# Start of a three-layer interaction network: the loads of the second pair on another queue and at another time, and the rotations of the first pair ahead of those of the second

## The chip, the cores and the metric

One core of a Trainium2 chip. The metric is the device time of the kernel in microseconds, as the median of several runs. Engines: TensorE (PE; its weight loads are PEld), VectorE (DVE), ScalarE (ACT), GpSimd (POOL), and SyncE (SP), which here only issues DMAs and waits. ScalarE issues DMAs too. Everything is float32.

## What is computed

With x0 of shape (B, M, D) = (2048, 32, 16) and three weights W of shape (32, 32, 64), (32, 64, 64) and (32, 64, 64):

```python
xk = x0
for W in (W0, W1, W2):
    xk = relu(einsum('bmd,bhd,mhk->bkd', x0, xk, W))
    outs.append(sum(xk, axis=2))
y = concatenate(outs, axis=1)
```

Each layer is a matmul whose contraction runs over all pairs (m, h) of a row of x0 and a row of xk, with the columns (b, d).

## The kernel before, in words

**Columns and pairs.** The 32768 columns (b, d) are cut into 32 pairs of two blocks of 512 columns. A period of the schedule has two pairs, so there are 16 periods, and a last short one.

**Rotations.** The products x0[m] * xk[h] are made for 128 (m, h) combinations at a time. For that, `x0rot` holds x0 with its rows rotated: partition 32q + r of rotation a is row (r + 4a + q) mod 32. It is filled by DMA from `x0_twice`, a copy of x0 in DRAM with the rows written twice, so that a rotation is one window of 32 rows. SP makes that copy pair by pair (`make_twice`, L234), and each engine that loads from it waits for its semaphore `twice_made`. `load_group` (L221) loads one group of rotations for some of the four quarters q; the five groups are rotations (0,1), (2,3), (4), (5) and (6,7). `x0rot` has three slots: pair 0 in slot 0, pair 1 in slot 1, pair 2 in slot 2. Each group of each slot has a semaphore of its own, `x_landed`. `x0rep` is x0 four times over, without rotation.

**A stage.** A stage is one layer of one pair. For layers 1 and 2, VectorE makes five chunks of two rotations each (`zv`, L418: half 0 of xk with rotations 0 to 7, half 1 with 6 and 7), POOL three chunks (`zp`, L356: half 1 with rotations 0 to 5), and TensorE multiplies each chunk with its weights into `acc` (L651), in the order v0 g0 v1 v2 g1 v3 v4 g2, where v is a chunk of VectorE's and g one of POOL's. Each chunk is 8 matmuls in the trace. `zv` has three buffers, `zp` four, handed back by `zv_used` and `zp_used`. After a stage ScalarE applies the ReLU (`relu`, L496) and spreads the result over the 128 partitions for the next layer: eight copies to `half1`, eight to `xk0` (`fill`, L511), two to `xk1` (L540). VectorE sums the ReLU's output over d (`sum_over_d`, L382). A period runs stages 0 to 5; the layer and the pair of each are in `STAGES`. Stage 3 is layer 1 of the period's first pair, stage 4 layer 1 of its second, stage 5 layer 2 of the first.

**The first period** is written out by hand, in every engine's `first_period`, because layer 0 needs only five rotations (x0 times itself is symmetric; the weights of the two orders are added up by VectorE at L443, which sets `w0_summed`), and because the loads of `x0rot` would come too late for it. So TensorE makes the rotations of x0 itself: `turn(p, a)` (L669) multiplies rows of `x0rep` with a matrix of zeros and ones, `pick`, into one of three PSUM buffers (`TURN_BUF`: 0, 1, 2, 0 for pair 0; 1, 2, 0, 1, 0 for pair 1). VectorE's `first_unit(p, a)` (L435) multiplies that buffer with `x0rep` into half of a `zv` buffer, and TensorE's `unit(p, a)` (L676) multiplies the result with the weights of rotation a into `acc`. Unit (0,4) alone is made by POOL from a loaded rotation (L340). A turn waits until the last unit that read its PSUM buffer is made; a unit on VectorE waits until its `zv` buffer is free. After the last unit of pair 0, ScalarE applies the ReLU, and here TensorE spreads the result: `spread_half(1, ...)` (L685) gives `xk1`, which ScalarE copies to `half1` (L581) so that POOL can start stage 3, and `spread_half(0, ...)` gives `xk0` for VectorE's stage 3. The units of pair 1 use the same `acc`, and so follow the ReLU of pair 0.

**The order of the queues at the start.** Instructions of one engine run in the order in which they stand, DMA issues among them. ScalarE's: replicas and layer 0's weights, a wait for the first doubled copy, ten loads of pair 0 (quarters 2 and 3), a wait for the second doubled copy, four loads of pair 1 (groups 0 and 1, quarters 2 and 3), then `first_period`: wait for four units, ReLU of pair 0 (with the load of its activation table ahead of it), two loads of group 2, the copy to `half1`, four loads of groups 3 and 4, a wait for the units of pair 1, its ReLU, and the fills. SP's: the other halves of the same loads, with the doubled copies and the weights of layers 1 and 2 between them, then pair 2's replica and loads.

Of the kernel before, what the change touches and what calls it, by code (L numbers as in the profile page):

```python
# [21 lines left out]
Q = 4  # L22
# [5 lines left out]
A0 = 5  # L28
# [104 lines left out]
def build(nc, xt, w0, w0t, w1, w2, out):  # L133
# [7 lines left out]
    with ctx:  # L141
# [52 lines left out]
        def unit_made(eng, p, a):  # L194

            if (p, a) == (0, A0 - 1):
                eng.wait_ge(unit4_made, 1)
            elif a % 2 == 0 and a < A0 - 1:
                eng.wait_ge(half_made, 2 * p + a // 2 + 1)
            else:  # L200
                eng.wait_ge(zv_ready, 3 * p + a // 2 + 1)
# [14 lines left out]
        def load_group(eng, p, slot, g, qs=range(Q)):  # L216
            a0, na = LOADS[g][0], len(LOADS[g])
            for q in qs:
                window = twice[Q * a0 + q:Q * a0 + q + M, bass.ds(p * PAIRW, PAIRW)]
                src = bass.AP(tensor=window.tensor, offset=window.offset, ap=[[N, M], [Q * N, na], [1, PAIRW]])  # L220
                eng.dma_start(x0rot[M * q:M * q + M, slot, a0:a0 + na, :], src).then_inc(x_landed[slot][g], 16)  # L221
# [4 lines left out]
        @block.sync  # L226
        def _(sp):
            for _ in range(PER_TRIP):
                sp.sem_inc(rows_free, 1)

            def make_twice(p, u=None):
                cols = bass.ds((p if u is None else u * 6 + p) * PAIRW, PAIRW)
                for copy in range(2):
                    sp.dma_start(twice[M * copy:M * copy + M, cols], xt[:, cols]).then_inc(twice_made[p % 3], 16)  # L234

            def wait_twice(p, u=None):
                n = 32 * (p // 3 + 1)
                sp.wait_ge(twice_made[p % 3], n if u is None else u * 64 + n)

            load_rep(sp, 0, 0, range(2))  # L240
            make_twice(0)
            load_rep(sp, 1, 1, range(2))
            wait_twice(0)
            for g in (2, 0):
                load_group(sp, 0, 0, g, range(2))
            make_twice(1)
            sp.dma_start(w_sb[1][:], w1).then_inc(w12_landed[1], 16)
            for g in (1, 3, 4):
                load_group(sp, 0, 0, g, range(2))
            wait_twice(1)  # L250
            for g in range(len(LOADS)):
                load_group(sp, 1, 1, g, range(2))
            make_twice(2)
            sp.dma_start(w_sb[2][:], w2).then_inc(w12_landed[2], 16)
            make_twice(3)
            sp.wait_ge(xk0_ready[0], 1)
            load_rep(sp, 2, 0)
            wait_twice(2)
            for g in range(len(LOADS)):
                load_group(sp, 2, 2, g)  # L260
            make_twice(4)

            def next_pair(p, u=None):
                k, t = (5, (p - 3) // 2) if (p - 3) % 2 == 0 else (1, (p - 2) // 2)
                copied = When((p - 2) // 2, u).n(3, (p - 2) % 2 + 1)
                read_vec, read_pool = vec_made(When(t, u), k, VEC_CH), pool_made(When(t, u), k)

                sp.wait_ge(xk0_ready[0], copied)
                sp.sem_inc(gates_passed, 1)
                sp.wait_ge(zv_ready, read_vec)  # L270
                sp.sem_inc(gates_passed, 1)
                sp.wait_ge(zp_ready, read_pool)
                sp.sem_inc(gates_passed, 1)
                wait_twice(p, u)
                at = p if u is None else u * 6 + p
                load_rep(sp, at, p % 2)
                for g in range(len(LOADS)):
                    load_group(sp, at, p % NX, g)
                if u is not None or p + 2 < NPAIR:
                    make_twice(p + 2, u)  # L280

            def store_period(t, u=None):

                w = When(t, u)
                sp.wait_ge(rows_turned, w.n(1, 0))
                sp.sem_inc(gates_passed, 1)
                if u is not None or t > 1:
                    sp.wait_ge(out_stored, w.n(16 * 8, -16 * 8))
                    sp.sem_inc(rows_free, 1)
                for pair in (2 * t - 2, 2 * t - 1):  # L290
                    store(sp, pair, u, slice(0, 3), out_stored)

            next_pair(3)
            next_pair(4)
            next_pair(5)
            store_period(1)
            with sp.Fori(0, 4) as u:
                for i in range(6):
                    next_pair(6 + i, u)
                    if i % 2:  # L300
                        store_period(2 + i // 2, u)
            for p in range(30, NPAIR):
                next_pair(p)
            for t in range(14, NPERIOD):
                store_period(t)
            sp.wait_ge(rows_turned, NPERIOD + 1)
            store(sp, NPAIR - 2, None, slice(0, 3), end_stored)
            store(sp, NPAIR - 1, None, slice(0, 2), end_stored)
            sp.wait_ge(rows_turned, NPERIOD + 2)
            store(sp, NPAIR - 1, None, slice(2, 3), end_stored, range(2))  # L310
            sp.wait_ge(out_stored, 16 * 8 * (NPERIOD - 1))
            sp.wait_ge(end_stored, 16 * 12)
# [61 lines left out]
        def _(dve):  # L374
# [63 lines left out]
            def first_period():  # L438
                w = When(0)
                first_unit(0, 0)  # L440
                first_unit(0, 1)
                dve.wait_ge(w0_landed, 64)
                nc.vector.tensor_tensor(w0_sb[:], w0_sb[:], w0t_sb[:], ALU.add).then_inc(w0_summed, 1)  # L443
                first_unit(0, 2)
                first_unit(0, 3)
                first_unit(1, 0)
                first_unit(1, 1)
                sum_over_d(w, 0)
                for a in range(2, A0):
                    first_unit(1, a)  # L450
                for k in (3, 4, 5):
                    stage(w, k)
# [23 lines left out]
        def _(act):  # L476
# [94 lines left out]
            def first_period():  # L571

                act.wait_ge(zv_ready, len(VEC_CHUNKS0) - 1)
                act.wait_ge(unit4_made, 1)
                act.sem_inc(zv_ready, 1)  # L575
                act.sem_inc(xk0_ready[0], 1)
                relu(When(0), 0)
                load_group(act, 1, 1, 2, range(2, Q))
                act.wait_ge(xk1_ready, 1)
                for blk in range(2):  # L580
                    last = nc.scalar.copy(half1[:, 0, BLK * blk:BLK * blk + BLK], xk1[:, BLK * blk:BLK * blk + BLK])  # L581
                last.then_inc(half1_ready, 1)
                for g in (3, 4):
                    load_group(act, 1, 1, g, range(2, Q))
                act.wait_ge(zv_ready, 2 * len(VEC_CHUNKS0))
                act.sem_inc(xk0_ready[0], 1)
                rest(When(0))
# [19 lines left out]
            act.wait_ge(twice_made[0], 32)  # L607
            for g in (2, 0, 1, 3, 4):
                load_group(act, 0, 0, g, range(2, Q))
            act.wait_ge(twice_made[1], 32)  # L610
            for g in (0, 1):
                load_group(act, 1, 1, g, range(2, Q))
            first_period()
            with act.Fori(0, TRIPS) as u:  # L614
                for j in range(PER_TRIP):
# [12 lines left out]
        def _(pe):  # L628
# [68 lines left out]
            def first_period():  # L697
                w = When(0)
                warm()
                pe.wait_ge(pick_made, 7)  # L700
                turn(0, 0)
                turn(0, 1)
                pe.wait_ge(pick_made, 13)
                turn(0, 2)
                turn(0, 3)
                pe.wait_ge(w0_summed, 1)
                unit(0, 0)
                turn(1, 0)
                turn(1, 1)
                unit(0, 1)  # L710
                turn(1, 2)
                turn(1, 3)
                for a in (2, 3, 4):
                    unit(0, a)
                pe.wait_ge(pick_made, 16)
                turn(1, 4)
                pe.wait_ge(spread_made, 5)
                pe.wait_ge(act_ready[0], 1)
                unit_made(pe, 1, 1)
                spread_half(1, xk1, xk1_ready)  # L720
                unit_made(pe, 1, 3)
                spread_half(0, xk0[1], xk0_ready[1])
                for a in range(A0):
                    unit(1, a)
                pe.wait_ge(w12_landed[1], 16)
                stage(w, 3)
                stage(w, 4)
                pe.wait_ge(w12_landed[2], 16)
                stage(w, 5)
# [31 lines left out]
```

## Time and profile before

| what | value |
|---|---|
| time, median of 3 runs | 1050.23 us (1049.04 to 1050.53) |
| the profiled execution | 1051.06 us, span 1049.3 us |
| PE busy | 1036.3 us, 99% of the span |
| DVE busy | 947.8 us, 90% |
| POOL busy | 881.4 us, 84% |
| ACT busy | 764.2 us, 73% |
| DMA moved | 163.53 MB, mean 156 GB/s |

The times of the rows below are microseconds from the span's start. A row of the timeline gives start, length, engine, line, operation, output and inputs, the number of instructions merged into it, and in brackets the idle time ahead of it with what ended it. "SPq" and "ACTq" are DMA issues of SP's and ScalarE's sequencers. One `turn`, `unit` or `spread_half` is four matmuls in the trace.

### The profile page before, as it was taken

The numbers are of one execution on the slowest core, as the hardware profiler recorded it, in microseconds if no ns is written. First come the engines' busy times: TensorE is split into PE (matmuls) and PEld (weight loads), VectorE is DVE, ScalarE is ACT, GpSimd is POOL, SyncE is SP. The second block draws the span as 40 slices with busy tenths as digits, with TensorE's granted clock in tenths as the row PEclk, the third lists the DMA queues.
The fourth block names the chain that finished last, engine by engine and source line by source line (L and its number), as shares of the span: only waits on it lengthen the run. The fifth ranks groups of instructions, "written<-read, shape, count | busy, mean of one in ns | idle before, by whom it ended". The sixth has DMA issues, their size and how long they took to land.

```text
span 1049.3 us, 16517 instructions
## 1 busy us (share of the span) xinstructions
PE 1036.3 (99%) x4800; PEld 345.5 (33%) x4800; DVE 947.8 (90%) x535; ACT 764.2 (73%) x1293; POOL 881.4 (84%) x220
## 2 busy tenths in 40 slices
PE   7999999999999999999999999999999999999998
PEld 2333333333333333333333333333333333333332
DVE  4789898998989999899898998999899898998986
ACT  0677878777787787778778787777877778787782
POOL 3997978878987897978969788797888888789695
PEclk9999999999999999999999999999999999999999
DMA  9969397492966849479285884928859196692500
GB/s 271 280 168 233 71 213 173 109 235 55 218 156 138 190 100 233 112 168 219 69 190 128 205 181 98 224 67 195 191 130 234 48 227 135 158 217 62 123 1 8
DMA packets 67460, 163.53 MB, mean 156 GB/s; under 512 B 27936, under 2 KB 28192, under 8 KB 67360
## 3 DMA queue, kind: packets, MB, share of 16 engines
q1 hardware_dynamic: 65280, 157.34, 64.9%
q10 hardware_dynamic: 2080, 4.99, 1.6%
q8 instruction: 46, 0.75, 0.3%
q14 instruction: 54, 0.44, 0.2%
HBM read 160.69 MB, written 9.96 MB: 163 GB/s over the span
## 4 chain that ended last, share of the span: by engine, by line
PE 90%; issue 3%; DVE 2%; ACT 2%; ACTq 0%; DVEq 0%
PE acc L651 89%; DVE zv L418 2%; ACT half L511 1%; PE acc L676 1%; ACT xk L552 0%; DVE sums L382 0%; PE xk L669 0%; PE xk L685 0%; ACT act_sb L496 0%; DVEq L416 0%; ACTq L614 0%; DVE rows L388 0%; DVEq L413 0%; ACTq L550 0%; ACTq L521 0%
## 5 line engine op out<-in xcount | busy, mean ns | idle before, releaser
L356 POOL TENSOR_TENSOR zp<-x0rot,half 128x2048 f32<-128x2048 f32 x192 | 871.9, 4576 | 152.2 <-ACT half L511 135.3
L418 DVE TENSOR_TENSOR zv<-x0rot,xk 128x2048 f32<-128x2048 f32 (+1 forms) x410 | 882.7, 2202 | 78.9 <-ACT xk L511 58.1
L651 PE MATMUL acc<-zv,w_sb 128*64 128x512 f32 x3160 | 713.3, 593 | 2.1 <-DVE zv L418 2.1
L651 PEld LDWEIGHTS acc<-zv,w_sb 128*64 128x64 f32 x3160 | 225.4, 137 | 457.4 <-issue 394.3
L651 PE MATMUL acc<-zp,w_sb 128*64 128x512 f32 x1536 | 362.4, 592 | 0.0
L511 ACT COPY xk<-act_sb 32x512 f32<-32x512 f32 x504 | 292.6, 581 | 64.2 <-DVE zv L418 58.2
L511 ACT COPY half<-act_sb 32x512 f32<-32x512 f32 x504 | 310.6, 616 | 19.6 <-issue 12.5
L651 PEld LDWEIGHTS acc<-zp,w_sb 128*64 128x64 f32 x1536 | 111.2, 137 | 218.4 <-issue 216.9
L496 ACT ACTIVATE act_sb<-acc 128x512 f32<-128x512 f32 x96 | 57.4, 598 | 170.9 <-PE acc L651 165.5
L382 DVE TENSOR_REDUCE sums<-act_sb 128x32 f32<-128x512 f32 x96 | 65.1, 678 | 10.8 <-ACT act_sb L496 10.8
L540 ACT COPY xk<-half 128x512 f32<-128x512 f32 x126 | 69.8, 587 | 1.5
L552 ACT COPY xk<-x0rep 128x512 f32<-128x512 f32 x60 | 33.2, 588 | 0.4
L435 DVE TENSOR_TENSOR zv<-xk,x0rep 128x1024 f32<-128x1024 f32 x9 | 10.6, 1217 | 8.4 <-PE xk L669 5.9
L496 ACT ACT_TABLE_LOAD x1 | 1.3, 1283 | 19.2 <-ACTq L575 19.2
L669 PE MATMUL xk<-x0rep,pick 32*128 32x512 f32 x36 | 9.2, 707 | 5.2 <-DVE zv L435 5.1
L676 PE MATMUL acc<-zv,w_sb 128*64 128x512 f32 x40 | 11.0, 686 | 0.4 <-DVE w_sb L443 0.4
L328 POOL TENSOR_SCALAR_AFFINE_SELECT pick<-pick 64x128 f32<-64x128 f32 x15 | 4.6, 305 | 2.2 <-POOL pick L321 0.2
L669 PEld LDWEIGHTS xk<-x0rep,pick 32*128 32x128 f32 x36 | 2.8, 216 | 10.9 <-issue 9.1
L388 DVE STREAM_TRANSPOSE rows<-sums 128x192 f32<-128x192 f32 (+2 forms) x18 | 6.2, 349 | 0.1
L676 PEld LDWEIGHTS acc<-zv,w_sb 128*64 128x64 f32 x40 | 2.9, 157 | 8.8 <-issue 6.9
L694 PE MATMUL acc<-act_sb 128*64 128x256 f32 x20 | 4.5, 640 | 1.2 <-DVE act_sb L375 1.2
L581 ACT COPY half<-xk 128x512 f32<-128x512 f32 x2 | 1.1, 589 | 5.8 <-remote 5.8
(15 smaller groups left out, 13.2 us busy)
## 6 DMA issues: line engine op xcount, KB each, us to landing
x0rot<-x_twice SPq DMA_DIRECT2D x372, 256.0 KB, 7.8
x0rot<-x_twice SPq DMA_DIRECT2D x248, 128.0 KB, 8.4
x0rep<-xt SPq DMA_DIRECT2D x124, 128.0 KB, 2.7
x_twice<-xt SPq DMA_DIRECT2D x64, 128.0 KB, 10.6
x0rot<-x_twice ACTq DMA_DIRECT2D x12, 256.0 KB, 11.4
out<-rows SPq DMA_DIRECT2D x124, 12.0 KB, 6.6
x0rot<-x_twice ACTq DMA_DIRECT2D x8, 128.0 KB, 10.3
w_sb<-w SPq DMA_DIRECT2D x2, 512.0 KB, 15.4
```

Of the source, the lines that this page charges most:

```text
L356: i = nc.gpsimd.tensor_tensor(zp[:, zi], x0rot[:, slot, CH * c:CH * c + CH, :], half1[:, o % 2, :].unsqueeze(1).to_broadcast([128, CH, PAI ...
L382: nc.vector.tensor_reduce(sums[:, (2 * w.tc + dp) % RING, layer, :], act_sb[:, h, :].rearrange("p (b d) -> p b d", d=D), axis=AX.X, op=ALU ...
L388: nc.vector.transpose(rows[:, at, layers, :], sums[:, at, layers, :]).then_inc(rows_turned, 1)
L418: i = nc.vector.tensor_tensor(zv[:, z % NZV, 0:na], x0rot[:, slot, a:a + na, :], xk[:, :].unsqueeze(1).to_broadcast([128, na, PAIRW]), ALU ...
L435: i = nc.vector.tensor_tensor(zv[:, z % NZV, a % 2, :], x, x0rep[:, p, :], ALU.mult)
L496: nc.scalar.activation(act_sb[:, h, :], acc[h][:, :], ACT.Relu).then_inc(act_ready[h], 1)
L511: last = nc.scalar.copy(dst[32 * q:32 * q + 32, BLK * blk:BLK * blk + BLK], act_sb[row:row + 32, parity, :])
L540: last = nc.scalar.copy(xk1[:, BLK * blk:BLK * blk + BLK], half1[:, o % 2, BLK * blk:BLK * blk + BLK])
L552: last = nc.scalar.copy(xk0[k % 2][:, BLK * blk:BLK * blk + BLK], x0rep[:, e, BLK * blk:BLK * blk + BLK])
L651: last = nc.tensor.matmul(acc[half_of(w, k)][K * blk:K * blk + K, :], lhsT, z[:, i, BLK * blk:BLK * blk + BLK], start=first, stop=end)
L669: last = nc.tensor.matmul(turn_buf[buf][:, BLK * blk:BLK * blk + BLK], pick[at:at + M, i, :, :], x0rep[at:at + M, p, BLK * blk:BLK * blk + ...
L676: last = nc.tensor.matmul(acc[0][K * blk:K * blk + K, :], w0_sb[:, a, :], zv[:, (3 * p + a // 2) % NZV, a % 2, BLK * blk:BLK * blk + BLK], ...
```

## The change

Three edits. ScalarE no longer issues loads of pair 1 ahead of `first_period`; it issues quarters 2 and 3 of groups 0, 1 and 2 after its copy to `half1`, behind a wait for the second doubled copy, and SP issues all four quarters of groups 3 and 4. VectorE adds the weights before unit (0,1). TensorE runs unit (0,1) right after (0,0), units (0,2) to (0,4) ahead of turns (1,2) and (1,3), and `spread_half(1)` and units (1,0) and (1,1) ahead of turn (1,4).

```diff
@@ block.sync
             wait_twice(1)
             for g in range(len(LOADS)):
-                load_group(sp, 1, 1, g, range(2))
+                load_group(sp, 1, 1, g, range(2) if g < 3 else range(Q))
@@ block.vector, first_period
                 first_unit(0, 0)
-                first_unit(0, 1)
                 dve.wait_ge(w0_landed, 64)
                 nc.vector.tensor_tensor(w0_sb[:], w0_sb[:], w0t_sb[:], ALU.add).then_inc(w0_summed, 1)
+                first_unit(0, 1)
                 first_unit(0, 2)
@@ block.scalar, first_period
                 relu(When(0), 0)
-                load_group(act, 1, 1, 2, range(2, Q))
                 act.wait_ge(xk1_ready, 1)
...
                 last.then_inc(half1_ready, 1)
-                for g in (3, 4):
+                act.wait_ge(twice_made[1], 32)
+                for g in range(3):
                     load_group(act, 1, 1, g, range(2, Q))
@@ block.scalar
             for g in (2, 0, 1, 3, 4):
                 load_group(act, 0, 0, g, range(2, Q))
-            act.wait_ge(twice_made[1], 32)
-            for g in (0, 1):
-                load_group(act, 1, 1, g, range(2, Q))
             first_period()
@@ block.tensor, first_period
                 unit(0, 0)
+                unit(0, 1)
                 turn(1, 0)
                 turn(1, 1)
-                unit(0, 1)
+                unit(0, 2)
+                unit(0, 3)
+                unit(0, 4)
                 turn(1, 2)
                 turn(1, 3)
-                for a in (2, 3, 4):
-                    unit(0, a)
-                pe.wait_ge(pick_made, 16)
-                turn(1, 4)
                 pe.wait_ge(spread_made, 5)
                 pe.wait_ge(act_ready[0], 1)
                 unit_made(pe, 1, 1)
                 spread_half(1, xk1, xk1_ready)
+                unit(1, 0)
+                unit(1, 1)
+                pe.wait_ge(pick_made, 16)
+                turn(1, 4)
                 unit_made(pe, 1, 3)
                 spread_half(0, xk0[1], xk0_ready[1])
-                for a in range(A0):
+                for a in range(2, A0):
                     unit(1, a)
```

## Rows read from the trace of the kernel before

**Rows 1.** Busy time by stretch: us, PE, PEld, DVE, ACT, POOL, PEclk, DMA share, GB/s.

```profile
18.70:23.05 4.35, 0.01 (x1) 0.04 (x2) 1.97 (x3) 1.88 (x2) 0.00 (x0) 1.00 1.03 305
23.05:29.90 6.85, 6.85 (x20) 2.53 (x22) 2.20 (x2) 1.07 (x2) 1.87 (x1) 0.50 1.04 319
32.80:1044.00 1011.20, 1009.06 (x4694) 336.49 (x4694) 932.57 (x520) 760.67 (x1288) 867.17 (x191) 1.00 0.66 153
```

**Rows 2.** Timeline of PE, turns (L669) and units (L676) of the first period.

```profile
8.44 1.13 PE L669 MATMUL xk<-x0rep,pick 32*128 32x512 f32 x4 [0.22 <-DVE zv L435]
9.93 1.08 PE L676 MATMUL acc<-zv,w_sb 128*64 128x512 f32 x4 [0.36 <-DVE w_sb L443]
10.94 1.35 PE L669 MATMUL xk<-x0rep,pick 32*128 32x512 f32 x8
12.21 1.08 PE L676 MATMUL acc<-zv,w_sb 128*64 128x512 f32 x4
...
15.87 2.79 PE L676 MATMUL acc<-zv,w_sb 128*64 128x512 f32 x12
...
23.04 1.22 PE L669 MATMUL xk<-x0rep,pick 32*128 32x512 f32 x2 [4.38 <-DVE zv L435]
...
26.75 6.05 PE L676 MATMUL acc<-zv,w_sb 128*64 128x512 f32 x20
```

**Rows 3.** Timeline of ACT and of its DMA issues, first period.

```profile
6.64 12.29 ACTq L221 DMA_DIRECT2D x0rot<-x_twice  x14
...
12.12 0.48 ACTq L221 DMA_DIRECT2D x0rot<-x_twice  x1
...
17.13 0.85 ACTq L221 DMA_DIRECT2D x0rot<-x_twice  x2
...
19.16 1.28 ACT L496 ACT_TABLE_LOAD   x1 [19.16 <-ACTq L575]
...
20.45 0.60 ACT L496 ACTIVATE act_sb<-acc 128x512 f32<-128x512 f32 x1
...
26.88 0.59 ACT L581 COPY half<-xk 128x512 f32<-128x512 f32 x1 [5.83 <-remote]
```

**Rows 4.** Timeline of DVE, first period.

```profile
7.07 2.35 DVE L435 TENSOR_TENSOR zv<-xk,x0rep 128x1024 f32<-128x1024 f32 x2 [5.92 <-PE xk L669]
9.34 0.54 DVE L443 TENSOR_TENSOR w_sb<-w_sb,w0t_sb 128x320 f32<-128x320 f32 x1
9.80 2.34 DVE L435 TENSOR_TENSOR zv<-xk,x0rep 128x1024 f32<-128x1024 f32 x2
...
21.08 0.69 DVE L382 TENSOR_REDUCE sums<-act_sb 128x32 f32<-128x512 f32 x1 [5.28 <-ACT act_sb L496]
21.68 2.35 DVE L435 TENSOR_TENSOR zv<-xk,x0rep 128x1024 f32<-128x1024 f32 x2
...
30.38 11.08 DVE L418 TENSOR_TENSOR zv<-x0rot,xk 128x2048 f32<-128x2048 f32 x5 [3.94 <-PE acc L676]
43.28 2.29 DVE L418 TENSOR_TENSOR zv<-x0rot,xk 128x2048 f32<-128x2048 f32 x1 [1.82 <-ACT xk L511]
```

**Rows 5.** Timeline of POOL, first period.

```profile
10.73 2.35 POOL L340 TENSOR_TENSOR zv<-x0rot,x0rep 128x1024 f32<-128x1024 f32 x1 [0.24 <-DMA x0rot<-x_twice]
28.03 22.61 POOL L356 TENSOR_TENSOR zp<-x0rot,half 128x2048 f32<-128x2048 f32 x5 [14.94 <-ACT half L581]
```

**Rows 6.** DMA issues under way at 3.27, 11.92, 14.07, 17.54, 28.19 us: KB each, us to landing.

```profile
w0t_sb<-w0t ACTq DMA_DIRECT2D x1, 96.0 KB, 4.6
...
x0rot<-x_twice SPq DMA_DIRECT2D x1, 256.0 KB, 11.8
...
x0rot<-x_twice SPq DMA_DIRECT2D x1, 256.0 KB, 14.7
...
x0rot<-x_twice ACTq DMA_DIRECT2D x1, 256.0 KB, 14.7
...
x0rot<-x_twice ACTq DMA_DIRECT2D x1, 256.0 KB, 12.7
```

## The prediction

> **What bounds the kernel now.** I read the stretches of the trace first. From 32.80 us to the end TensorE is busy for 1009.06 of 1011.20 us, at a granted clock of 1.00 [rows 1]. So whatever the other engines do after that, the end comes when TensorE has worked through its list, and an edit of the first period can pay only by moving the moment at which `stage(w, 3)`, the first L651 work, starts: now 32.82, the end of the last unit (26.75 + 6.05 = 32.80) [rows 2]. Ahead of that point there are two losses. TensorE has nothing to do from 18.70 to 23.05 (0.01 us busy of 4.35), and after this idle time its clock is granted at 0.50 (1.2 GHz) until 29.90: 6.85 us busy at half rate, which is 3.4 us of full-rate work lost [rows 1].
>
> Then I asked what ends the idle time. The last unit of pair 0 ends at 15.87 + 2.79 = 18.66 [rows 2]. ScalarE's queue issues its loads up to 6.64 + 12.29 = 18.93, then comes the activation table load at 19.16 (1.28 us) and the ReLU at 20.45 [rows 3]. VectorE waited 5.28 us for that ReLU, sums at 21.08, and makes unit (1,2) from 21.68 to about 22.9 [rows 4]; TensorE's turn (1,4), next on its list, waits for that unit and starts at 23.04 [rows 2]. The spreads that open layer 1 stand behind that turn. So the chain is: ScalarE's issues, table load, ReLU, sum, unit, turn, spreads, units, stage 3.
>
> **The change, part by part.**
>
> *Four loads leave the way of the ReLU.* The ten issues for pair 0 start at 6.64, the tenth ends at 12.12 + 0.48 = 12.60 [rows 3]. After them ScalarE now waits for pair 1's doubled copy and issues four loads until 18.93. With both gone, the next thing is unit (0,3) (made by 12.2, below) and POOL's unit, 10.73 + 2.35 = 13.08 [rows 5]. The table load then runs from about 13.2 to 14.4, under TensorE's units, and costs the path nothing; if TensorE were done by then it would cost up to 1.28.
>
> *VectorE adds the weights before unit (0,1).* From start to start a unit takes (9.34 - 7.07) / 2 = 1.14, and the last of two ends 2.35 - 1.14 = 1.21 after its start; the add takes 9.80 - 9.34 = 0.46 from start to start, 0.54 to its end [rows 4]. It now starts at 8.21 and ends at 8.75 if the weights are there: the last of them lands 4.6 after an issue under way at 3.27, at 7.9 [rows 6], 0.3 ahead of it. Unit (0,1) runs 8.67 to 9.88, (0,2) from 9.81 as before, (0,3) ends at 12.16. The add is worth little by itself: unit (0,0) on TensorE starts after turn (0,3), 8.44 + 1.13 = 9.57, not at 9.93.
>
> *TensorE's new order.* Step sizes at full clock [rows 2]: a unit ahead of a turn 10.94 - 9.93 = 1.01; two turns side by side 12.21 - 10.94 = 1.27; three units in a row 2.79, so 0.9 each; a lone turn 1.13. Unit (0,0) 9.57, (0,1) 10.47, turns (1,0) and (1,1) 11.48, units (0,2) to (0,4) from 12.75 to 15.54, turns (1,2) and (1,3) from 15.56 to 16.83. The ReLU starts at 15.6 (it starts 0.05 after a unit's end when nothing else holds it), ends at 16.2, VectorE sums, and unit (1,2) starts 0.60 later [rows 4], at 16.8; it ends at 18.0 and (1,3) at 19.2. TensorE does not wait for the ReLU.
>
> No row shows a spread at full clock. Its bounds: 0.57 a piece, half of a turn, if it overlaps its neighbour fully, and 1.24, one third of what a turn and two spreads took at half clock (26.75 - 23.04 = 3.71) [rows 2]; I take a lone turn's 1.13, the same shape of matmul, and 1.27 for turn and spread together. So `spread_half(1)` runs 16.83 to 17.96, units (1,0) and (1,1) from 17.96, turn (1,4) with `spread_half(0)` from 19.87 to 21.14, units (1,2) to (1,4) until 23.93. VectorE makes unit (1,4) from 21.0, the turn's end, and can start stage 3's first product 1.14 later, at 22.15. In the trace this product starts at 30.38 [rows 4] and TensorE's stage 3 2.44 later. So stage 3 starts at 24.6, set by VectorE, 0.7 after TensorE is free.
>
> *The clock.* TensorE has no gap over 0.5 us between 9.6 and 23.9 in this schedule, where it had 4.35. I take the clock at 1.00 throughout, so the 3.4 us come back; the other end is a low stretch as long as now.
>
> *What POOL and the loads do then.* POOL started 1.15 after ScalarE's first copy of `half1` (28.03 - 26.88) [rows 3, 5]; `xk1` is there at 18.0, so POOL starts at 19.2 and gives a product every 4.52 (22.61 / 5): 23.7, 28.3, 32.8. TensorE takes 1.72 for each chunk (8 matmuls of 1009.06 / 4694 us) [rows 1] and wants POOL's at 26.3, 31.5 and 36.6. VectorE gives one every 2.2 (11.08 / 5) [rows 4]. The loads of pair 0 become the closest neighbour: group 1 lands at 11.9 + 11.8 = 23.7 and group 4 at 14.1 + 14.7 = 28.8 [rows 6]. VectorE wants them at 24.4 and 28.8, and TensorE would feel them some 2 us later. I cost them at nothing; no edit touches their issue.
>
> *The moved loads.* ScalarE issues six from about 18.1, 12.29 / 14 = 0.88 or less each [rows 3], done by 23.4, ahead of its ReLU for pair 1 at 23.95. Behind this ReLU hang the fills: VectorE starts stage 4's first product 43.28 - 32.80 = 10.5 after the unit's end [rows 2, 4], so at 34.4, ready at 36.9 against 38.4 on TensorE. SP issues 14 instead of ten, so the next doubled copies, the weights of layer 2 and pair 2's replica go out later by four issues, 1.7 at ScalarE's 0.43 each and 3.5 at 0.88 [rows 3], into a queue in which a load issued at 17.5 lands at 32.3 and the last of pair 1, issued at 28.2, at 40.9 [rows 6]. The bytes ahead are the same. Pair 1 is wanted by POOL at 32.8 and its last group at 41.7: margins of 0.5 to 0.8 before an engine waits, over 2 before TensorE does. The Trainium skill (DMA: Bandwidth & Descriptors, Issuing engines are not separate DMA queues) says that transfers from both queues run on the same 16 engines and that spreading them saves only the time to initiate them, which is usually small. By the first half no landing changes and the sum stands, and the trace agrees: the load issued at 14.1 on SP's queue and the one issued at 17.5 on ScalarE's both took 14.7 [rows 6]. The second half is a rival below.
>
> **The sum.** Stage 3 moves from 32.82 to 24.6: 8.2 us, of which 3.4 are the clock, 4.35 the idle time, the rest small gaps. The profiled execution took 1051.06 with a span of 1049.3, 0.8 above the median of 1050.23; on its own scale the sum is 1042.9, on the median's 1042.0. If VectorE's tail were hidden and spreads cost their lower bound, stage 3 would start near 23.4: 1040.8. With both spreads at the upper bound and nothing overlapping the turn, TensorE is free at 25.1: 1042.5.
>
> **Rivals.**
> *The clock falls anyway* (0.12). The level fell after idle time, but the new list has stretches of turns and spreads that use 32 rows, and in the trace the low level lasted through 3.7 us of just these [rows 1, 2]. A low stretch as long as now costs 3.4: 1045.4. Against it: the turns around 8 to 9 us did not bring it down. The Trainium skill (TensorE: Matmul & The Clock Gate, Part 1) says that the throttled clock is the default, released by activity, with a phase that varies from run to run.
> *The transfers bound the first stages* (0.10). Pair 0's groups or pair 1's rotations land 2 to 5 us later than now; TensorE pays what exceeds its 2 us: 1042.5 to 1045.
> *Only the issue time is saved* (0.04). If turning loads around gives back no more than its four issues, 18.93 - 17.13 = 1.8 us [rows 3], because some other wait holds the ReLU, the time is 1048.4. This is what the second half of the page's rule would make of it; against it stands that ScalarE's wait for the copy, 12.60 to 17.13, and not its issuing, fills most of 12.60 to 18.93.
> *Slower* (0.03). ScalarE's six issues stand between POOL's copy and the ReLU of pair 1. Break-even is where they end about 33.8, one us after that ReLU's place now: 15.7 us for six, 2.6 each. The trace has 0.88 in the mean. At 3.0 each it would be 1052.5.
>
> **How the numbers follow.** Forecast 1042.0, chance 0.71. The range of 1040.6 to 1045.6 takes in the bounds of the spreads, the clock rival and the transfers. A measurement of this kernel tells 0.2%, 2.1 us, from no change. Faster: 0.71 + 0.12 + 0.10 = 0.93; within 0.2%: 0.04; slower: 0.03.
>
> **What would show it.** Right: the table load near 13.2, the ReLU near 15.6, POOL's first product near 19.2, L651 on TensorE from about 24.6, no stretch at 0.50 after 6 us, and TensorE busy without gaps from there. Wrong: a stretch at 0.50 (clock), idle time of TensorE ahead of L651 chunks between 25 and 50 us ended by VectorE or POOL after a load (transfers), a ReLU that still starts after 18 us, or a ReLU of pair 1 later than 24 us.

## The result, and the profile after

The changed kernel took 1040.12 us in the median of four runs (1038.96 to 1040.44), the kernel before 1049.63 in the same comparison (1048.91 to 1050.53). The ratio is 0.9907, with a 95% interval of 0.9890 to 0.9924: 9.5 us faster, where 8.2 were forecast. The predicted time of 1042.0 is 1.9 too high, and the measured one lies 0.5 below the range of 1040.6 to 1045.6. (The ratio is not the quotient of the two medians.) A second comparison, further down, gave 1039.65 and a ratio of 0.9901.

First the timeline of TensorE in the first period of the changed kernel. The turns are now L666, the units L673, the spreads L682 and the stages L648.

```profile
7.06 2.36 PE L666 MATMUL xk<-x0rep,pick 32*128 32x512 f32 x8 [0.26 <-POOL pick L328]
9.35 1.94 PE L673 MATMUL acc<-zv,w_sb 128*64 128x512 f32 x8
11.22 1.14 PE L666 MATMUL xk<-x0rep,pick 32*128 32x512 f32 x8
12.29 2.83 PE L673 MATMUL acc<-zv,w_sb 128*64 128x512 f32 x12
15.05 1.14 PE L666 MATMUL xk<-x0rep,pick 32*128 32x512 f32 x8
16.15 1.13 PE L682 MATMUL xk<-act_sb,spread 32*128 32x512 f32 x4
17.20 1.94 PE L673 MATMUL acc<-zv,w_sb 128*64 128x512 f32 x8
...
20.98 2.79 PE L673 MATMUL acc<-zv,w_sb 128*64 128x512 f32 x12
23.87 0.65 PE L648 MATMUL acc<-zv,w_sb 128*64 128x512 f32 x2
```

The rows in which turn (1,4) and `spread_half(0)` run side by side are left out, and the last row is cut off by the window. The only idle time in brackets is 0.26 us, at 7.06; in [rows 2] one row had 4.38. Stage 3 starts at 23.87, forecast 24.6, before 32.82. ScalarE's timeline shows why the idle time is gone:

```profile
6.08 6.10 ACTq L221 DMA_DIRECT2D x0rot<-x_twice  x10
14.15 1.28 ACT L496 ACT_TABLE_LOAD   x1 [14.15 <-ACTq L575]
15.45 0.60 ACT L496 ACTIVATE act_sb<-acc 128x512 f32<-128x512 f32 x1
17.31 0.59 ACT L580 COPY half<-xk 128x512 f32<-128x512 f32 x1 [1.26 <-PE xk L682]
...
18.15 1.87 ACTq L221 DMA_DIRECT2D x0rot<-x_twice  x4
23.82 0.60 ACT L496 ACTIVATE act_sb<-acc 128x512 f32<-128x512 f32 x1 [5.44 <-PE acc L673]
```

The ReLU of pair 0 starts at 15.45 instead of 20.45, POOL's copy at 17.31 instead of 26.88, and the six moved loads are issued by 20.0, well ahead of the ReLU of pair 1. The table load ends at 15.43, 0.3 us after the last unit (12.29 + 2.83 = 15.12), and the ReLU starts behind it: POOL's unit came 0.9 us later than I had it, so the last 0.3 us of the table load were not covered.

Busy time by stretch (columns as in [rows 1]). The clock is at 1.00 from the turns on:

```profile
5.00:24.00 19.00, 18.54 (x90) 5.17 (x88) 14.14 (x13) 3.13 (x5) 11.17 (x16) 1.00 1.02 286
24.00:1035.00 1011.00, 1009.57 (x4696) 333.75 (x4695) 932.49 (x521) 761.35 (x1289) 866.92 (x191) 1.00 0.67 155
```

Stage 3 starts 8.95 us earlier. But the two profiled executions differ by 10.9 us (spans 1049.3 and 1038.4), so 1.9 more were won behind that point, where the prediction said that nothing could be. (This is more than the 9.5 of the medians because the profiled execution of the kernel before, at 1051.06, was 1.4 above its median.) Take the last products of both timelines. Before, then after:

```profile
1043.29 1.89 PE L651 MATMUL acc<-zp,w_sb 128*64 128x512 f32 x8
```

```profile
1032.41 1.89 PE L648 MATMUL acc<-zp,w_sb 128*64 128x512 f32 x8
```

The same work lies 10.88 apart here, and 8.95 apart at the start of stage 3. In between, a marker that both traces have is ScalarE's last ReLU ahead of the first turn of its loop, at 251.39 before and 243.85 after: 7.54 apart. So the lead first shrinks by 1.4 us, and then grows by 3.3. It grows at the turns of the loop and nowhere else: ScalarE's ReLUs of the two traces lie 8.38 us apart between the first and the second turn (at 285.19 and 276.81, and still at 442.99 and 434.61), then 9.28, 10.01 and 10.88 behind the next three.

**Where it shrinks.** Among the waits of the changed kernel between 23 and 80 us are two groups that end with a transfer; in the trace before no product of stages 3 to 5 waited for one.

```profile
DVE zv L418 <- DMA x0rot<-x_twice: 4.0, 3, 2.1
...
POOL zp L356 <- DMA x0rot<-x_twice: 2.2, 2, 1.7
```

(The columns are us in total, times, longest us.) VectorE got groups of pair 0 only at 26.68 and 30.06, and the last of pair 1 at 44.76; POOL got pair 1 at 34.32. The lead falls from 8.95 to 7.54 us by this. Of these 1.4 us, 0.7 are idle time of TensorE in front of single chunks (25.40 us busy of 26.13 between 23.87 and 50); the rest shows as chunks that take longer.

**Where it grows.** This is what ScalarE does behind the turn of its loop in the kernel before, a row that the prediction had not looked at. The second row recurs with 3.0 to 3.2 us at 446.78, 638.27 and 829.96:

```profile
251.39 0.60 ACT L496 ACTIVATE act_sb<-acc 128x512 f32<-128x512 f32 x1 [2.28 <-PE acc L651]
255.11 1.25 ACT L511 COPY half<-act_sb 32x512 f32<-32x512 f32 x2 [3.12 <-issue]
```

And in the kernel after, at the same place:

```profile
243.85 0.60 ACT L496 ACTIVATE act_sb<-acc 128x512 f32<-128x512 f32 x1 [2.28 <-PE acc L648]
244.63 2.50 ACT L511 COPY half<-act_sb 32x512 f32<-32x512 f32 x4 [0.19 <-ACT act_sb L496]
```

"issue" is time in which the engine waited for nothing that the profile shows. Before, ScalarE stood 3.12 us behind the branch that closes a turn of its loop; its copies to `half1`, then POOL, `xk0` and VectorE came later, and TensorE stood 0.53 us at each of four turns (the waits of 200 to 1030 us: TensorE for VectorE's L418, 2.1 us, four times) and ran the chunks around it later still. After, the pause is 0.19 and TensorE stands nowhere behind 50 us. The profiles have one more trace of it, a DMA queue that brings instructions (q14; the columns are packets, MB and share). In the whole execution it moved 54 packets before and 34 after. During ScalarE's first pause, from 251.9 to 255.1 us, it was the only queue at work before, and between 243.8 and 246 us of the kernel after no queue moved anything. Page of the kernel after, then the pause of the kernel before:

```profile
q14 instruction: 34, 0.28, 0.1%
```

```profile
q14 instruction: 2, 0.02, 1.9%
```

### The profile page after: what moved, and what is told of

The parts are those of the page before. It is cut to its first block, busy times and chain, and to the rows that moved or that the text cites. A ratio compares the mean times of both kernels' runs of the same rounds, so it can differ in the third digit from the quotient of the medians.

```text
span 1038.4 us, 16517 instructions
## 1 busy us (share of the span) xinstructions
PE 1031.9 (99%) x4800; PEld 341.1 (33%) x4800; DVE 947.8 (91%) x535; ACT 764.5 (74%) x1293; POOL 881.3 (85%) x220
## 4 chain that ended last, share of the span: by engine, by line
PE 97%; DMA 2%; POOL 0%; issue 0%; DVE 0%; ACT 0%; POOLq 0%; DVEq 0%
PE acc L648 96%; DMA x0rot<-x_twice 2%; PE acc L673 0%; PE xk L666 0%; POOL pick L328 0%; DVE zv L418 0%; PE xk L682 0%; DVE sums L382 0%; ACT act_sb L496 0%; POOLq L328 0%; POOL pick L321 0%; ACT half L580 0%; POOL w0t_sb L318 0%; DVE rows L388 0%; POOL w_sb L317 0%
## 5 line engine op out<-in xcount | busy, mean ns | idle before, releaser
L418 DVE TENSOR_TENSOR zv<-x0rot,xk 128x2048 f32<-128x2048 f32 (+1 forms) x410 | 883.1, 2202 | 73.0 <-ACT xk L511 54.0
L648 PE MATMUL acc<-zv,w_sb 128*64 128x512 f32 x3160 | 712.3, 593 | 0.8 <-DVE zv L418 0.7
L648 PEld LDWEIGHTS acc<-zv,w_sb 128*64 128x64 f32 x3160 | 223.6, 137 | 457.3 <-issue 395.9
L648 PE MATMUL acc<-zp,w_sb 128*64 128x512 f32 x1536 | 362.2, 592 | 0.0
L648 PEld LDWEIGHTS acc<-zp,w_sb 128*64 128x64 f32 x1536 | 110.3, 137 | 219.3 <-issue 217.9
L673 PE MATMUL acc<-zv,w_sb 128*64 128x512 f32 x40 | 9.5, 604 | 0.0
L666 PE MATMUL xk<-x0rep,pick 32*128 32x512 f32 x36 | 6.8, 640 | 0.4 <-POOL pick L328 0.3
L673 PEld LDWEIGHTS acc<-zv,w_sb 128*64 128x64 f32 x40 | 2.4, 136 | 6.6 <-issue 4.8
L666 PEld LDWEIGHTS xk<-x0rep,pick 32*128 32x128 f32 x36 | 1.9, 184 | 5.2 <-issue 3.3
L340 POOL TENSOR_TENSOR zv<-x0rot,x0rep 128x1024 f32<-128x1024 f32 x1 | 2.4, 2367 | 1.2 <-DMA x0rot<-x_twice 1.2
(15 smaller groups left out, 10.9 us busy)
```

Source lines behind the costliest of these rows:

```text
L418: i = nc.vector.tensor_tensor(zv[:, z % NZV, 0:na], x0rot[:, slot, a:a + na, :], xk[:, :].unsqueeze(1).to_broadcast([128, na, PAIRW]), ALU ...
L648: last = nc.tensor.matmul(acc[half_of(w, k)][K * blk:K * blk + K, :], lhsT, z[:, i, BLK * blk:BLK * blk + BLK], start=first, stop=end)
L666: last = nc.tensor.matmul(turn_buf[buf][:, BLK * blk:BLK * blk + BLK], pick[at:at + M, i, :, :], x0rep[at:at + M, p, BLK * blk:BLK * blk + ...
L673: last = nc.tensor.matmul(acc[0][K * blk:K * blk + K, :], w0_sb[:, a, :], zv[:, (3 * p + a // 2) % NZV, a % 2, BLK * blk:BLK * blk + BLK], ...
```

## The experiments

Theory A: ScalarE has four instructions fewer ahead of its loop (SP took over four of its DMA issues), and the position of the loop in its program decides whether a turn needs a fetch of instructions. Theory B: the pause hung on the timing or the transfers. Beside these, I wanted the share of each edit, and whether the clock really followed from the idle time. All ratios are to the kernel before on the same chip.

One measure needs neither the start of the kernel nor the chip: the stretch in each profile from ScalarE's last ReLU ahead of the first turn to its very last ReLU. It covers all four turns and the same work everywhere.

| kernel | ScalarE's idle time put down to "issue", four turns | packets of q14 | stretch, us |
|---|---|---|---|
| before | 12.5 us | 54 | 793.84 |
| changed | none | 34 | 790.50 |
| changed, four increments | 12.5 us | 54 | 793.85 |
| changed, 24 increments | 8.8 us | 54 | 790.72 |
| before, four issues moved to SP | none | 34 | 790.87 |
| before, load edits alone | none | 34 | 790.46 |
| before, edits of order alone | 12.4 us | 54 | 793.72 |
| before, nine dummy products | 12.9 us | 54 | 799.53 |
| before, five wide dummy products | 12.6 us | 54 | 793.92 |

**The changed kernel with four increments.**

```diff
                 load_group(act, 0, 0, g, range(2, Q))
+            for _ in range(4):
+                act.sem_inc(spare, 1)
             first_period()
```

> The changed kernel with four increments of an unused semaphore on ScalarE ahead of its first period, so that as many ScalarE instructions stand ahead of its loop as in the kernel before. In the kernel before, ScalarE pauses 3.0 to 3.2 us behind each of four turns of its loop (branch at 251.74, next instruction 3.11 later), and TensorE loses 0.7 to 0.9 there; in the changed kernel the pause is 0.23 to 0.27 and nothing is lost. Theory A, the pause hangs on how many ScalarE instructions stand ahead of the loop: pauses near 3.1 us come back, TensorE stands 0.7 to 0.9 at four places, about 3.3 us longer than the changed kernel, 1043.4. Theory B, the pause hung on the timing of the start or on the transfers of the first period: the pauses stay at 0.25 and the time stays within 0.5 us of 1040.1.

1042.98 us, ratio 0.9922 (0.9909 to 0.9936). The pauses are back, here the first of them in ScalarE's timeline:

```profile
242.90 0.60 ACT L497 ACTIVATE act_sb<-acc 128x512 f32<-128x512 f32 x1 [2.28 <-PE acc L651]
246.54 1.25 ACT L512 COPY half<-act_sb 32x512 f32<-32x512 f32 x2 [3.04 <-issue]
```

Stage 3 starts at 23.76, so the start of the kernel is untouched, and the instruction queue has 54 packets again. Four instructions of 17 ns each, some 230 us ahead of the first turn, cost 2.9 us in the medians and 3.35 in the stretch of the table. (The medians come from two comparisons, and the intervals of their ratios overlap, so it is the trace that decides.) During the first pause q14 again moved two packets. This is what theory A forecast.

**The four issues of groups 3 and 4 moved to SP, alone.** The other direction: the kernel before with

```diff
             for g in range(len(LOADS)):
-                load_group(sp, 1, 1, g, range(2))
+                load_group(sp, 1, 1, g, range(2) if g < 3 else range(Q))
...
-                for g in (3, 4):
-                    load_group(act, 1, 1, g, range(2, Q))
```

> The kernel before, with the four loads of groups 3 and 4 (quarters 2 and 3, pair 1) issued by SP and no longer by ScalarE, nothing else. The first period stays as it is (ReLU at 20.45, turn (1,4) at 23.04, clock at 0.50 for 6.8 us, stage 3 at 32.8). Theory A: four ScalarE instructions fewer ahead of its loop, so the pauses fall from 3.1 to 0.25 us and the time by 3.3 to 1046.3. Theory B: no change, 1049.6.

1047.40 us, ratio 0.9967 (0.9955 to 0.9979), so 3.4 us faster than the 1050.78 of the kernel before on that chip. Behind the turn ScalarE goes on at once:

```profile
249.38 0.60 ACT L496 ACTIVATE act_sb<-acc 128x512 f32<-128x512 f32 x1 [2.29 <-PE acc L649]
250.17 1.88 ACT L511 COPY half<-act_sb 32x512 f32<-32x512 f32 x3 [0.19 <-ACT act_sb L496]
```

The ReLU of pair 0 is at 20.09 and the idle time 3.87, nearly as before. The low clock lasted only 3.4 us in this execution instead of 6.8, which its stage 3 at 30.81 shows; that is not part of the edit. The stretch of the table leaves it out and is 2.97 us shorter than before. So theory A holds in both directions.

**Twenty-four increments** instead of four.

> The changed kernel with 24 increments of an unused semaphore on ScalarE ahead of its first period instead of four. Theory A in its simplest form (more instructions ahead of the loop, pause of 3.1 us): 1043.4 again, with four pauses near 3.1. Theory A with a position in blocks of program memory: the pause can be anything between 0.25 and 3.1 or more, since the loop's start has moved on by 20 instructions. Theory B (the four increments acted through the timing of the start): more of them act more, the ReLU of pair 0 comes later by up to 1 us and the pauses are not the same at the four turns.

1039.65 us, ratio 0.9900 (0.9884 to 0.9916). The pause is neither of the two values:

```profile
243.00 0.60 ACT L497 ACTIVATE act_sb<-acc 128x512 f32<-128x512 f32 x1 [2.28 <-PE acc L651]
245.76 3.76 ACT L512 COPY half<-act_sb 32x512 f32<-32x512 f32 x6 [2.16 <-issue]
```

It is nearly the same at all four turns (8.8 us in total, the longest 2.3), and TensorE loses almost nothing by it: the stretch of the table is 0.2 us longer than in the changed kernel, where the pauses of 3.1 cost 3.3. So more instructions are not simply worse, and a pause of 2.2 us is nearly covered here, one of 3.1 is not. That the position inside a block of program memory sets its length fits, but three positions do not show the rule, which stays open.

**The load edits alone,** in the old order of TensorE and VectorE.

> The kernel before with the load edits alone (SP's and ScalarE's), old order on TensorE and VectorE. ReLU of pair 0 right behind the last unit: start near 18.7 instead of 20.45, turn (1,4) near 21.2 instead of 23.04, TensorE idle for 2.5 us instead of 4.35. If the shorter idle time still brings the clock down: stage 3 near 31.0; if it does not: near 27.7. Theory A (instruction count ahead of ScalarE's loop) adds 3.3 us of gain at the loop turns: 1044.6 or 1041.3. Theory B adds none of it: 1047.8 or 1044.6. The clock column and the pauses behind ScalarE's branches tell these four apart.

1044.05 us, ratio 0.9933 (0.9919 to 0.9947): 6.7 us less than the kernel before on that chip. The nearest time named is 1044.6, which two of the four cases gave; the clock column (it fell) and the missing pauses pick out theory A with a low clock. TensorE's idle time and the clock after it:

```profile
18.30:20.90 2.60, 0.00 (x0) 0.00 (x0) 1.93 (x3) 0.60 (x1) 0.00 (x0) 1.00 1.03 287
22.33:25.74 3.41, 3.41 (x12) 0.77 (x8) 1.05 (x1) 1.07 (x2) 1.16 (x1) 0.50 1.05 215
```

Stage 3 starts at 29.20, between my two values, because the clock fell for 3.4 us and not for 6.8. ScalarE goes on 0.19 us behind its turns, and no product waited for a transfer. Of the 7.0 us between this profiled execution and that of the kernel before, 3.6 are won at the start (32.82 to 29.20) and 3.4 at the turns of the loop.

**The edits of order alone,** with the old loads.

> The kernel before with the edits of order alone (VectorE and TensorE), loads as before. TensorE's units of pair 0 end near 15.1 and it waits for the ReLU, still at 20.45, from 16.3 to 21.1: idle for 4.8 us. If the clock falls as before: stage 3 near 32.2, time 1049.0; if it stays up: stage 3 near 28.8, 1045.6. ScalarE's instruction count is that of the kernel before, so by theory A the pauses of 3.1 us stay. If the order alone brings more than 4 us, my chain through the ReLU is wrong.

1049.81 us, ratio 0.9993 (0.9984 to 1.0002): nothing. TensorE is through with pair 0 earlier and then waits for the same ReLU:

```profile
21.53 2.08 PE L685 MATMUL xk<-act_sb,spread 32*128 32x512 f32 x4 [4.65 <-ACT act_sb L496]
...
32.19 1.94 PE L651 MATMUL acc<-zv,w_sb 128*64 128x512 f32 x8
```

The clock is at 0.50 from 20.84, still inside the idle time, to 27.66, and stage 3 starts at 32.19 as forecast. So the order is worth 0.6 in the start of stage 3 without the loads, and about 3 us of time with them (9.5 or more against 6.7).

**The idle time filled with dummy products.** The kernel before, with more of its warm-up products behind the last unit of pair 0; the output is the same.

```diff
                 for a in (2, 3, 4):
                     unit(0, a)
+                warm(9)
```

> The kernel before with nine dummy products on TensorE (into the accumulator that is not in use, the same form as its warm-up) behind the last unit of pair 0, where it stood idle from 18.7 to 23.0. They take 9 x 0.43 = 3.9 us and delay nothing. Theory: the low clock follows from the idle time, so the clock stays at 1.00 through the first period, the work that ran at half rate takes 3.4 us less, stage 3 starts near 29.4, and the time falls by 3.4 to 1047.4. Rival: the low clock comes from the turns and spreads, which use 32 rows; then it still falls to 0.50 after 23 us and the time does not move. ScalarE's instruction count is that of the kernel before: its pauses stay at 3.1 us in both.

1054.11 us, ratio 1.0033 (1.0021 to 1.0045), slower. The first period does what the theory on the clock says:

```profile
5.60:30.05 24.45, 22.20 (x122) 8.19 (x121) 13.95 (x13) 2.95 (x4) 9.39 (x14) 1.00 1.01 282
30.05:1048.00 1017.95, 1012.00 (x4698) 336.89 (x4696) 932.75 (x520) 760.60 (x1288) 867.95 (x192) 1.00 0.66 153
```

Stage 3 starts at 30.07, 2.75 earlier, and the clock was at 1.00 through the turns and spreads of 32 rows. But 36 matmuls more stand ahead of TensorE's own loop, and now TensorE pauses at its turns, without a releaser:

```profile
459.50 2.79 PE L651 MATMUL acc<-zv,w_sb 128*64 128x512 f32 x12 [1.42 <-issue]
```

Four such pauses (5.9 us idle in all) eat what was won and more. This was not forecast.

**The same with wide dummies:** five products of 512 columns instead of nine of 256, 20 matmuls in the trace instead of 36.

> The kernel before with five dummy products of 512 columns where the first filling of the idle time had nine of 256: 4.3 us of work from 20 matmuls instead of 36. Theory on the clock: stays at 1.00, stage 3 near 30.1, as with nine. On the loss of 5.7 us that the nine brought behind stage 3 (TensorE stood 1.2 to 1.7 us at each of four turns of its own loop): if it comes from the number of instructions ahead of TensorE's loop, it differs from 5.7 now, and if it is gone the time is 1047.5; if it came from the longer work of the first period, it stays at 5.7 and the time at 1053.9.

1047.98 us, ratio 0.9980 (0.9971 to 0.9988). In the profiled execution the clock stays at 1.00, stage 3 starts at 28.83, and TensorE has no pause of its own left; what it loses at the turns is the 0.53 of the kernel before, behind ScalarE's pauses of 3.0 to 3.4. So the loss of the run before came with the number of instructions ahead of TensorE's loop, and not with the longer work. The filling is worth 2.7 us in the medians and 4.0 between the profiled executions; of the 4.0, 0.95 is a ReLU that came earlier in this execution (19.50), which leaves 3.0 for the clock. It did not hold the clock up every time: the two slowest of its twelve executions, 1049.61 and 1051.29, had a mean granted clock of 0.998, like those in which it fell. Filling was not tried in the changed kernel, which has no such idle time.

**VectorE's add back behind unit (0,1),** in the changed kernel.

> The changed kernel with VectorE's add of the weights back behind unit (0,1). I forecast that the add is worth little: TensorE's unit (0,0) starts near 9.9 instead of 9.35, and all that follows shifts by 0.5 to 0.6, stage 3 to 24.4, time 1040.6. Rival: the gap is made up again because the ReLU, not the units, sets the pace; then stage 3 stays at 23.9.

1040.67 us, ratio 0.9906 (0.9891 to 0.9922), not to be told from the changed kernel. Unit (0,0) starts at 9.50 instead of 9.35, behind 0.31 us of idle time, and stage 3 at 23.76. The first turns began 0.2 earlier in this execution (5.44 instead of 5.66), so the add is worth at most a few tenths. VectorE waited 5.5 us and POOL 3.2 for transfers here, and the lead at the marker ahead of the first turn is 7.04, against 7.54.

**Turn (1,4) back ahead of the spreads,** in the changed kernel.

> The changed kernel with turn (1,4) back ahead of the spreads and the spreads side by side. TensorE then waits for VectorE's unit (1,2), which follows the ReLU: idle near 16.2 to 17.9, half1 and POOL's first product about 2 us later (20.6), units (1,0) to (1,4) behind both spreads, VectorE's first product of stage 3 held by the zv buffer that unit (1,1) hands back. Stage 3 near 24.8, 0.9 later than in the changed kernel, clock still 1.00, since 1.7 us idle are less than the 2.6 that brought it down with the loads alone: 1041.0. Rival: the idle time brings the clock down and it costs 2 to 4 us.

1040.74 us, ratio 0.9905 (0.9890 to 0.9921). On the clock the rival held in the profiled execution (1041.28): 1.57 us of idle time, ending at 18.11, and then

```profile
20.15:23.57 3.42, 3.42 (x10) 1.00 (x10) 0.41 (x1) 1.07 (x2) 2.27 (x1) 0.50 1.07 296
26.40:1036.00 1009.60, 1008.98 (x4696) 337.00 (x4696) 932.26 (x520) 761.55 (x1289) 866.60 (x191) 1.00 0.67 155
```

Stage 3 starts at 26.38, 2.5 later than in the changed kernel, but the span is only 1.1 longer (1039.5 against 1038.4): behind 26.4 TensorE is idle for 0.6 us of 1009.60 and no product waits for a transfer. What the changed kernel wins by starting stage 3 ahead of 26.4 us it gives back in part to the loads. The median is only 0.6 longer for a second reason: of the four executions two had a mean granted clock of 0.998 (1041.28 and 1041.17) and two of 1.000 (1039.85 and 1040.31). With the same kernel and the same order of work the clock fell in one half and not in the other, so the idle time alone does not decide it. Nor did it fall behind TensorE's pauses of 1.2 to 1.7 us at the turns in the run with nine dummy products.

**Balanced queues.** The load of rotations 6 and 7 of pair 0 for quarter 1 goes to ScalarE's queue, group 2 of pair 1 to SP's.

```diff
-                load_group(sp, 0, 0, g, range(2))
+                load_group(sp, 0, 0, g, range(2) if g < 4 else range(1))
...
-                load_group(act, 0, 0, g, range(2, Q))
+                load_group(act, 0, 0, g, range(2, Q) if g < 4 else range(1, Q))
...
-                load_group(sp, 1, 1, g, range(2) if g < 3 else range(Q))
+                load_group(sp, 1, 1, g, range(2) if g < 2 else range(Q))
...
-                for g in range(3):
+                for g in range(2):
                     load_group(act, 1, 1, g, range(2, Q))
```

> The changed kernel with the load of rotations 6 and 7 of pair 0 for quarter 1 moved from SP's queue to ScalarE's, and in return group 2 of pair 1 (quarters 2 and 3) from ScalarE to SP. In the changed kernel ScalarE's queue is through with pair 0 some 4 us before SP's and then takes half of the transfers for pair 1, while VectorE waits for groups 3 and 4 of pair 0 (0.76 and 1.09 us) and for group 4 of pair 1 (2.14 us); TensorE loses 1.2 us. Theory: the order of the queues makes these waits, so group 4 of pair 0 lands 1 to 2 us earlier, the waits of stage 3 go, and the time falls by 0.4 to 1.2, to 1039 to 1039.7. Rival: the transfers are bound by their sum and what is won at pair 0 is lost at pair 1: no change. ScalarE has one instruction fewer ahead of its loop than the changed kernel; the pauses should stay at 0.25.

1039.69 us, ratio 0.9904 (0.9889 to 0.9919). Its waits for transfers were shorter, 2.5 and 1.1 us, and TensorE stood nowhere. To know whether that is the edit or the execution, both kernels ran once more on one chip.

> The changed kernel as it is, for a comparison on one chip with the balanced queues: 1040.1, TensorE losing 0.4 to 1.3 us to transfers ahead of 50 us, pauses of ScalarE at 0.25.

> The kernel with balanced queues as it is, on the same chip as the changed one: 0.4 to 1.2 us below it, 1039.3, with no loss of TensorE to transfers over 0.2 us. Rival: within 0.3 us of it.

The changed kernel took 1039.65 (ratio 0.9901, 0.9885 to 0.9916), the balanced one 1041.00 (0.9907, 0.9892 to 0.9922). Now it is the balanced kernel whose products wait longer:

```profile
DVE zv L418 <- DMA x0rot<-x_twice: 5.0, 3, 2.2
...
POOL zp L356 <- DMA x0rot<-x_twice: 2.9, 1, 2.9
```

The changed one had 1.7 and 2.0 us. So the waits for the transfers change from one execution to the next by more than the balance of the queues moves them, and the balance is worth nothing that these runs can tell. The Trainium skill (DMA: Bandwidth & Descriptors, Issuing engines are not separate DMA queues) has transfers of both queues interleave on the same engines, and these runs agree with it: moving loads between the queues made no difference that can be told.

## Why the prediction was right, and where it was wrong

**The chain through the ReLU: right.** The forecast was the ReLU near 15.6 (15.45), POOL's first product near 19.2 (18.46), stage 3 at 24.6 (23.87). The runs of parts show the chain from two sides: with the order alone the ReLU holds everything (stage 3 starts 0.6 earlier), with the loads alone the ReLU comes 2.1 earlier and stage 3 3.6, most of the difference being the shorter stretch of low clock.

**The terms of the start: nearly right, 0.75 us too dear, and in part by luck.** Up to turn (1,4) all steps err the same way and add up to 0.8 (19.07, forecast 19.87): turns in pairs leave 1.07 and not 1.27 between them and the next work, a spread alone 1.05 and not 1.13. VectorE's last unit and first product follow this turn, which brings its product forward by the same amount. But turn (1,4) with `spread_half(0)` took 1.91 and not 1.27, so TensorE was free at 20.98 + 2.79 = 23.77, only 0.16 before its forecast, and the 0.7 that it was to wait for VectorE had gone. POOL's unit was late, so the table load was not covered for its last 0.3 us.

**The clock: right in direction, its price one execution's figure.** It stayed at 1.00 (2.4 GHz) in the profiled executions in which TensorE had work, also through turns and spreads, as the fillings show. The low stretch (1.2 GHz) is 6.8 us long in some profiled executions and 3.4 in others, so the 3.4 us that I booked is one execution's figure: over all executions of the kernel before the mean granted clock goes from 0.994 (1052.64 us) to 0.998 (1048.22). The forecast for the run with the early turn, that its idle time would be too short to bring the clock down, was wrong for two of its four executions.

**The transfers: wrong in part.** "I cost them at nothing" was the step. Margins of 0 to 0.8 us before an engine waits were in the text, but I took the landings of one execution as fixed: VectorE got group 4 of pair 0 at 30.06, where I had 28.8, and POOL got pair 1 at 34.32, where it wanted it at 32.8. They cost 1.4 us of the lead in the profiled execution, and between 0 and 2 in others. Why the landings vary so much stays open.

**What bounds the kernel behind the first period: wrong, and this is what put the time outside the range.** The step that failed is the first one: "an edit of the first period can pay only by moving the moment at which `stage(w, 3)`, the first L651 work, starts". The edit paid 3.3 us behind that moment, and without them the time would have been inside the range, as the run with four increments was (1042.98). TensorE's 2.1 us of idle time in 1011 looked too small to ask about. But it stood at four turns of a loop, caused by ScalarE's pause, and it was only the visible part: chunks around it were late too, 3.3 us in all. The edit removed it through the number of ScalarE's instructions ahead of the loop, which the prediction had not counted, though its own text had the four issues that went to SP. The Trainium skill (Runtime: NRT & Kernel Launch, Instruction fetch mechanics) says that a taken branch whose target is not in the window of instructions held on chip waits for a fetch by DMA. The traces agree: 54 packets of instructions in every run with pauses of 2.2 us or more, 34 or 35 in those without, and in the kernel before two of these packets inside the first pause. Neither tells how the length of the pause follows from the position.

The sum of the profiled executions is then: 8.95 at the start, minus 1.4 for the transfers, plus 3.3 at the loop's turns, 10.9. So beside the forecast of 8.2, which was 0.75 too small, two terms of opposite sign were left out: because they partly cancel, the time is nearer to the forecast than the loop's term alone would leave it. The slower rival was far off: the six issues took 0.45 us each, not 2.6.

## What to carry to other kernels

If a kernel has a loop, look at the first instruction of each engine behind each branch, and at its idle time put down to "issue", before and after any edit ahead of the loop: here four instructions more or less on one engine moved the time by 3 us, as much as a real improvement, while 24 more moved it by next to nothing. When an edit is judged by its time alone, this effect can be taken for the edit's own; a run with as many harmless instructions as the edit removed tells them apart. And two edits of one chain are to be judged together: the new order alone was worth nothing, because the ReLU still stood behind the loads. To tell the parts of a gain apart, take the distance between the same instruction in two traces at several places: where it jumps, the gain is made.

## What the runs showed of the hardware

- A pause of an engine behind the turn of its own loop, with no releaser in the profile: ScalarE 3.0 to 3.2 us in the kernel before and with four increments, 2.2 us idle with 24, 0.2 with four DMA issues fewer; TensorE 1.2 to 1.7 us with 36 matmuls (and their 36 weight loads) more ahead of its loop, none with 20. Two packets of the instruction queue q14 lie inside ScalarE's first pause in the kernel before and with four increments, none at the same place in the changed kernel.
- TensorE's clock fell to 0.50 in profiled executions with 1.57, 2.64, 3.87, 4.38 and 4.65 us of idle time, and did not behind longest gaps of 0.93, 1.01 or 1.12 us in the first period (the last behind dummy products), nor behind four gaps of 1.22 to 1.74 us at the turns of the run with nine dummy products. It fell 0.7 us before the idle time of 4.65 had ended, and 0.03 to 2.0 us after the end of the others; the low stretch was 3.4 or 6.8 us. The kernel with 1.57 us of idle time in its profiled execution had the low clock in two of four executions.
- Transfers of the same loads, in the same order, made VectorE wait 1.7 us in one execution of the changed kernel and 4.0 in another, and 2.5 and 5.0 in two of the kernel with balanced queues.
